# A graph network on one core: one-hot rows made as compared words, thirteen blocks kept in the weights stage, short stages joined

## The diff under test

In the gate stage a row of a one-hot matrix is no longer compared byte by byte with 128 fp32 positions. The position is divided into a quarter (position >> 2, compared in bf16 with 0..31) and a byte (position & 3), for which a 32-bit word is prepared whose value has the fp8 one in that byte; the product of both fills 32 words. In the weights stage 13 blocks stay in SBUF instead of 4 slots in turn, the second pass takes the kept blocks first, and the write of the table is issued inside the stage. The first loads and gathers of the two cold loops move into the stage of sums. The cold loops, the regrouping of the windows (now TensorE products instead of DRAM) and the elu form one stage. The first norm, the norm before the second layer and the last norm with its time rows and loads are one stage each.

```diff
-                dve.tensor_tensor(to[:, i % HB, a:b, :], along(c["iota"][:], b - a), bc(loc[:, i % 2, a:b], P), ALU.is_equal,
-                                  saturate=False).then_inc(s_hot, 1)
+                link(dve.tensor_scalar(byte[:], loc[:], 3, None, ALU.bitwise_and))
+                link(dve.tensor_scalar(word[:, at], byte[:], float(2 ** 26), float(531 * 2 ** 21), ALU.mult, ALU.add))
+                link(dve.tensor_scalar(loc[:], loc[:], 2, None, ALU.arith_shift_right))
+                link(dve.tensor_copy(quarter[:, at], loc[:]))
...
+                    dve.tensor_tensor(same[:, m % 2, 0:b - a, :], along(count[:], b - a),
+                                      bc(quarter[:, i % 2, v, a:b], W4), ALU.is_equal).then_inc(s_same, 1)
...
+                    dve.wait_ge(s_same, m + 1)
+                    to = (hot_s if side == "s" else hot_d)[:, i % HB, a:b, :].bitcast(I32)
+                    dve.tensor_tensor(to, same[:, m % 2, 0:b - a, :], bc(word[:, i % 2, v, a:b].bitcast(F32), W4), ALU.mult
+                                      ).then_inc(s_hot, 1)
...
+    R = 13
+    ORDER = list(range(J - R, J)) + list(range(J - R))
+    EARLY = 2
-    hotT = m.sb("we_hotT", [P, 4, NW, P], F8)
+    hotT = m.sb("we_hotT", [P, R, NW, P], F8)
...
-            for x in range(2 * J):
+            for j in range(J):
+                if j >= R:
+                    sp.wait_ge(s_laid, NR * (j - R + 1))
+                load(j, j % R)
+            for y in range(R, J):
+                sp.wait_ge(s_got, y - R + 1)
+                load(ORDER[y], SLOT[y])
...
+            pool.wait_ge(s_table, 16)
             for k in range(NW):
                 pool.indirect_dma_start(far[:, k].rearrange("p n f -> p (n f)"), None, table,
...
+            act.dma_start(table.rearrange("(b p) w -> p b w", p=P), hp[:].rearrange("p b i f -> p b (i f)")).then_inc(s_table, 16)
...
-                sp.dma_start(moved[WIN[k]:WEND[k], :], acc[0:WEND[k] - WIN[k], k, :]).then_inc(s_out, 16)
-            sp.wait_ge(s_out, 16 * NW)
-            sp.dma_start(sums[:], moved.rearrange("(b p) w -> p b w", p=P)).then_inc(s_back, 16)
+                        ins = pe.matmul(ps[:, 6 + g, H1 * j:H1 * j + H1], wide[0:w, at:at + P], acc[0:w, k, :], start=(k == ks[0]),
+                                        stop=(k == ks[-1]))
...
-    time_rows(nc, ps, a, te)
+        last_nodes(nc, Memory(nc, ctx), ps, a, te, x, h, tmp, kept, w_in)
-    layer_norm(nc, "ln3", x[:], h[:], tmp[:], relu=True)
-    send(nc, "load3", [(kept, x[:]), (w_in[:, 0, :], a["W_in"])])
```

More of the change, by code:

```diff
@@ L772, in _ @@
             link(dve.tensor_copy(trips, count[:]))
[L775 to L805, removed]
@@ L808, in turn @@
[L808 to L826, removed]
@@ L829, in times @@
[L829 to L849, removed]
@@ L1127, in gate_edges @@
     names = ["near", "at", "hot", "turned", "copied", "rows", "emb", "prod", "msg", "rest", "split2", "sum", "added",
-             "link", "second", "back"]
+             "link", "second", "back", "same"]
     with stage(nc, "gate", *names, *[f"rec{k}" for k in range(HB)], *[f"outh{k}" for k in range(HB)], "outt0", "outt1",
@@ L1348, in _ @@
             link(dve.memset(gate[:], 1.0))
+            link(dve.tensor_copy(count[:], c["iota"][:, 0:W4]))
             at_nodes(0)
             dve.wait_ge(s_at, 4)
-            for n in range(NM):
-                one_hot(0, n)
+            for n in range(0, NM, 2):
+                same_quarter(0, range(n, n + 2))
+                one_hots(0, range(n, n + 2))
             for u in range(U + 4):
@@ new lines, in sum_edges, with _ @@
+def sum_edges(nc, c, ps, m, cold, acc, x, h, tmp, recip):
+    MIXED = 12
+    PB = 10
+    touch = lambda b: [k for k in range(NW) if WIN[k] < P * (b + 1) and WEND[k] > P * b]
+    assert all(touch(b) == [FINE + b - MIXED] for b in range(MIXED, NB)) and all(k < FINE for b in range(MIXED) for k in touch(b))
+    wide = m.sb("se_wide", [P, 3 * P])
+    groups = [range(a, min(a + PB, MIXED)) for a in range(0, MIXED, PB)]
+    of_group = lambda g: ps[:, 6 + g, 0:H1 * len(groups[g])].rearrange("p (b f) -> p b f", f=H1)
+    n = len(ColdSums.SEMS)
+    with stage(nc, "sum_edges", "wide", "done", "moved", "step", "low", "exp", *[f"{k}_{i}" for i in range(2) for k in ColdSums.SEMS]
+               ) as (block, s_wide, s_done, s_moved, s_link, s_low, s_exp, *sems):
+        for i, one in enumerate(cold):
+            one.signals(*sems[n * i:n * i + n])
+        @block.sync
+        def _(sp):
+            for one in cold:
+                one.load(sp)
+        @block.gpsimd
+        def _(pool):
+            for a in (0, 2 * P):
+                pool.memset(wide[:, a:a + P], 0.0).then_inc(s_wide, 1)
+            pool.tensor_copy(wide[:, P:2 * P], c["ident"][:]).then_inc(s_wide, 1)
+            for one in cold:
+                one.fetch(pool)
+        @block.tensor
+        def _(pe):
+            for one in cold:
+                one.products(pe)
+            pe.wait_ge(s_wide, 3)
+            pe.wait_ge(s_done, 1)
+            for g, bs in enumerate(groups):
+                for j, b in enumerate(bs):
+                    ks = touch(b)
+                    for k in ks:
+                        w, at = WEND[k] - WIN[k], P - (WIN[k] - P * b)
+                        ins = pe.matmul(ps[:, 6 + g, H1 * j:H1 * j + H1], wide[0:w, at:at + P], acc[0:w, k, :], start=(k == ks[0]),
+                                        stop=(k == ks[-1]))
+                ins.then_inc(s_moved, 1)
+        @block.scalar
+        def _(act):
+            for one in cold:
+                one.exps(act)
+            act.wait_ge(s_low, 1)
+            act.activation(tmp, tmp, ACT.Exp).then_inc(s_exp, 1)
+        @block.vector
+        def _(dve):
+            for one in cold:
+                one.softmax(dve)
+            dve.sem_inc(s_done, 1)
+            link = Link(dve, s_link)
+            rest = slice(MIXED, NB)
+            link(dve.tensor_scalar(recip[:, rest], acc[:, FINE:NW, H], 1e-30, None, ALU.max))
+            for g, bs in enumerate(groups):
+                dve.wait_ge(s_moved, g + 1)
+                link(dve.tensor_scalar(recip[:, bs[0]:bs[-1] + 1], of_group(g)[:, :, H], 1e-30, None, ALU.max))
+            link(dve.reciprocal(recip, recip))
+            dve.tensor_tensor(h[:, rest, :], acc[:, FINE:NW, 0:H], bc(recip[:, rest], H), ALU.mult)
+            for g, bs in enumerate(groups):
+                s = slice(bs[0], bs[-1] + 1)
+                link(dve.tensor_tensor(h[:, s, :], of_group(g)[:, :, 0:H], bc(recip[:, s], H), ALU.mult))
+            dve.tensor_scalar(tmp, h, 0.0, None, ALU.min).then_inc(s_low, 1)
+            dve.wait_ge(s_exp, 1)
+            link(dve.scalar_tensor_tensor(h, h, 0.0, tmp, ALU.max, ALU.add))
+            link(dve.scalar_tensor_tensor(x, h, -1.0, x, ALU.add, ALU.add))
@@ L2171, in weigh_edges @@
+def weigh_edges(nc, c, ps, m, lists, table, w1, w1_2, sel, off, nmax, prob, spill_src, far, hotT_next, hot_next,
+                hp):
     RG = [range(k, min(k + 8, NW)) for k in range(0, NW, 8)]
@@ L2173, in weigh_edges @@
     J = NB + 1
-    hotT = m.sb("we_hotT", [P, 4, NW, P], F8)
+    R = 13
+    ORDER = list(range(J - R, J)) + list(range(J - R))
+    SLOT = [j % R for j in ORDER[:R]] + [j % R for j in ORDER[:J - R]]
+    LOADS = [(J - 1 - n) // R + 1 for n in range(R)]
+    EARLY = 2
+    hotT = m.sb("we_hotT", [P, R, NW, P], F8)
     sparts = m.sb("we_sparts", [P, J, 3, KT], BF16)
@@ L2226, in _ @@
                         pe.matmul(ps[:, bank, 0:P * len(half)], off[:],
[L2227 removed]
+                                  hotT[:, j % R, half[0]:half[-1] + 1, :].rearrange("p k e -> p (k e)"), start=True, stop=False)
                         for n, k in enumerate(half):
@@ L2233, in _ @@
             pe.wait_ge(s_max, 1)
[L2234 to L2238, removed]
+            for y in range(J):
+                if y >= R:
+                    pe.wait_ge(s_in[SLOT[y]], 16 * (LOADS[SLOT[y]] + 1))
+                if y >= 2:
+                    pe.wait_ge(s_shift, 2 * y - 3)
                 for k in range(NW):
-                    ins = pe.matmul(ps[:, 4 + j % 2, 3 * k:3 * k + 3], hotT[:, x % 4, k, :], mparts[:, k, :], start=True,
+                    ins = pe.matmul(ps[:, 4 + y % 2, 3 * k:3 * k + 3], hotT[:, SLOT[y], k, :], mparts[:, k, :], start=True,
                                     stop=True)
@@ L2250, in _ @@
                 act.copy(rows[:, j % 2, :], turned_bank[0:3 * KT, :]).then_inc(s_rows, 1)
-            for j in range(J):
-                act.wait_ge(s_shift, 2 * j + 2)
-                act.activation(prob[:, j, :], shift[:, j % 2, :], ACT.Exp).then_inc(s_prob, 1)
+            for y, j in enumerate(ORDER):
+                act.wait_ge(s_shift, 2 * y + 2)
+                act.activation(prob[:, j, :], shift[:, y % 2, :], ACT.Exp).then_inc(s_prob, 1)
         @block.vector
@@ L2284, in _, with gather_sums @@
             weight = lambda j: w1[:, j, 0:NW] if j < NB else w1_2
```

(142 more changed lines are left out.)

418 lines of the change are left out of this document (212 added, 206 removed).

## What the kernel has to compute

```python
x = x + L0(relu(x)...)            # gated message sum and norm, then four attention rounds
x = x + L1(norm(x))               # softmax over each node's edges, sum of weighted rows, elu
x = x + L2(norm(x))               # five propagation steps
x = x + L3(norm(x), time rows)    # three convolutions

# L0, its first part
gate = silu(edge_attr @ F1W + F1b) @ F2W + F2b + (ei * (ej @ adapt)).sum(-1)
msg  = gate * h[dst] * (cw * mj)[:, None]
h    = _ln(h + segment_sum(msg, src) / tot, gn, bn)
# L1
ex  = exp(logits - seg_max[dst]);  a = ex / segment_sum(ex, dst)[dst]
rst = segment_sum(soft_label[src] * a[:, None], dst);  elu(rst)
```

## Where the time went without the edit

| | |
|---|---|
| median of three runs | 5735.73 us (5726.5 to 5742.05) |
| profiled execution's own time | 5728.73 us |
| its span in the profile | 5727.1 us |
| PE, DVE, ACT, POOL busy | 74%, 66%, 47%, 47% |
| mean granted TensorE clock | 0.795 |
| gate stage | about 1380 to 2062 us |
| second layer up to its elu | about 4180 to 4730 us |
| last layer's norm and time rows | about 5075 to 5106 us |

### Profiler output for the unedited kernel

How to read it: one execution, slowest core, us unless ns; L and a number is a source line. 1 busy time by engine, 2 the same in 40 slices (tenths; PEclk the granted TensorE clock), 3 DMA queues, 4 the chain that set the end, 5 groups by cost and what they waited for, 6 DMA issues and landing times. The chain is left out here.

```text
span 5727.1 us, 187973 instructions
## 1 busy us (share of the span) xinstructions
PE 4227.5 (74%) x78577; PEld 3558.0 (62%) x78577; DVE 3781.4 (66%) x9024; ACT 2668.1 (47%) x8230; POOL 2690.5 (47%) x2711
## 2 busy tenths in 40 slices
PE   6677776652666648985997799599838756978887
PEld 3333443331555538984996699489725745977786
DVE  6555565554999967985996799489758436445244
ACT  3222222211666647984996699489700324101310
POOL 2666666675766626772774477277620430000000
PEclk7555556655999969996997899699858877988897
DMA  9222222224776746644662665366444525000000
GB/s 353 53 56 56 59 57 57 56 65 103 187 206 184 198 112 171 177 131 105 176 175 68 162 177 165 71 175 178 111 55 158 184 78 214 3 9 4 4 4 10
DMA packets 523731, 653.70 MB, mean 114 GB/s; under 512 B 321088, under 2 KB 349188, under 8 KB 519637
## 3 DMA queue, kind: packets, MB, share of 16 engines
q1 hardware_dynamic: 486165, 591.29, 36.8%
q0 software_dynamic: 34176, 48.89, 3.7%
q10 hardware_dynamic: 2496, 0.98, 0.1%
HBM read 460.88 MB, written 180.09 MB: 112 GB/s over the span
## 5 line engine op out<-in xcount | busy, mean ns | idle before, releaser
L299 POOL DMA_INDIRECT edges<-sb_bk_rec,sb_bk_pos x782 | 791.0, 1011 | 504.6 <-issue 225.3
L1644 ACT ACTIVATE sb_at_val<-banks,sb_at_prob 128x49 f32<-128x49 f32 x3800 | 778.8, 347 | 32.3 <-PE banks L1569 25.5
L1692 DVE CUSTOM_DVE_ANT_0 sb_at_left<-banks,sb_at_others 128x512 f32<-128x512 f32 x1000 | 643.7, 659 | 96.3 <-PE banks L1550 89.8
L1529 PE MATMUL banks<-sb_near,sb_at_hotT_d 128*128 128x49 bf16 x11100 | 621.9, 185 | 35.8 <-issue 10.8
L1531 PE MATMUL banks<-sb_queryp,sb_at_hotT_s 128*128 128x49 bf16 x11400 | 637.3, 185 | 9.4 <-issue 9.1
L1529 PEld LDWEIGHTS banks<-sb_near,sb_at_hotT_d 128*128 128x128 fp8e4 x11100 | 567.3, 96 | 44.0 <-issue 33.9
L1531 PEld LDWEIGHTS banks<-sb_queryp,sb_at_hotT_s 128*128 128x128 fp8e4 x11400 | 563.2, 96 | 12.7 <-issue 11.6
L1486 POOL TENSOR_TENSOR sb_at_key<-sb_at_key,sb_at_attr 128x400 f32<-128x400 f32 (+1 forms) x400 | 373.2, 933 | 358.3 <-ACT sb_at_key L1617 341.4
L1627 ACT ACTIVATE sb_at_others<-sb_at_hotT_s,sb_at_minus_big 128x1536 bf16<-128x1536 fp8e4 (+2 forms) x400 | 534.0, 1335 | 2.7 <-DVE sb_at_tops L1692 2.7
L1493 POOL TENSOR_TENSOR sb_at_val<-sb_at_val 128x490 f32<-128x490 f32 (+1 forms) x400 | 387.5, 969 | 65.8 <-ACT sb_at_val L1644 64.4
L1495 POOL TENSOR_TENSOR sb_at_val<-sb_at_val 128x490 f32<-128x490 f32 (+1 forms) x400 | 386.0, 965 | 31.4
(11 more groups left out here) (743 smaller groups left out, 10660.7 us busy)
## 6 DMA issues: line engine op xcount, KB each, us to landing
edges<-sb_pad SPq DMA_DIRECT2D x95, 460.0 KB
sb_gt_rec<-edges SPq DMA_DIRECT2D x25, 1748.0 KB
sb_at_attr<-attr SPq DMA_DIRECT2D x100, 400.0 KB
sb_at_attr<-attr SPq DMA_DIRECT2D x100, 360.0 KB
sb_at_hot_s<-rows_src SPq DMA_DIRECT2D x100, 320.0 KB, 3.7
sb_we_hotT<-rows_dst_t SPq DMA_DIRECT2D x52, 592.0 KB, 3.9
sb_at_hotT_s<-rows_src_t SPq DMA_DIRECT2D x96, 320.0 KB, 3.5
sb_at_hotT_d<-rows_dst_t SPq DMA_DIRECT2D x96, 320.0 KB, 3.2
```

Of the source, the lines that this page charges most:

```text
L299: pool.indirect_dma_start(list1, bass.IndirectOffsetOnAxis(pos[:, t:t + 1], 0), rec[:, k, j, :], None).then_inc(sent[k], 16)
L1529: pe.matmul(ps[:, 0, H1 * j:H1 * j + H1], where, what, start=(n == 0), stop=(n == 2))
L1644: ins = act.mul(val[:, v % VB, j, 0, :], ps[:, 5, H1 * j:H1 * j + H1], prob[:, i % 2, k:k + 1])
L1692: dve.tensor_tensor_reduce(left[:, x % 2, 0:n], ps[:, 3 + x % 2, 0:n], others[:, w % 2, ks[0] - first:ks[-1] + 1 - first, :].rearrange("p ...
```

## Expected

The prediction took VectorE to bound the gate stage, busy 583 of 646 us. Its terms, 95 + 22 + 19 + 18 + 13 + 5 = 172 us off, less some 10 us for new waits, gave 5573 us, range 5510 to 5640.

## Timing with the edit

New time over old: 0.9845, so faster.

The kernel after takes 5642.69 us (median of four, 5640.99 to 5661.64) against 5738.89 us, the median of now four executions of the kernel before; the ratio is 0.9845, 95% interval 0.9823 to 0.9866. It is about 96 us less where about 162 were forecast (172 less 10), and lies 3 us above the stated range.

A forecast was written before the change was run, and what follows sets the result against it.

The forecast's parts named there:

- The gate falls from 26 to about 22 us a block, 95 us: Gate stage, bound by VectorE: cheaper one-hot comparisons shorten each block from 26 to about 22 us, 95 us over 25 blocks.
- 6.2 and 2.5: Gate block on VectorE: 6.2 us for half the elements at 1.3 ns, 2.5 us for eight more instructions and four short ones.
- the next limit: Gate stage: at about 22 us a block the DMA engines, near 0.85, come close.
- A quarter of the elements in two passes: Gate one-hots: each goes through VectorE twice with a quarter of the elements, half the elements at 1.3 ns, 6.2 us.
- Half of the loads saves 22 us in the weights' second pass: Weights stage, second pass of 53 us: 13 of 26 blocks kept, so half of the loads are needed, 22 us less.
- The joined stages: Stages outside the gate: waits, copies and barriers go; 19 us before weights, 18 cold loops, 13 last norm, 5 first norm.
- Table and norm before the weights: Before the weights stage: the table's write is no longer waited for, the norm's copies and barriers go, 19 us.
- cold loops and windows: First cold load to last window's row, 51 us: earlier first loads and fp32 products replacing the DRAM round trip save 18 us.
- last norm with its time rows: Last norm: it hides its weights' loads and time rows, 13 us.
- first norm: First norm: gives 5 us.
- It could end slower, at 5760 us: Gate's product slow beside GpSimd, early loads lengthening the weights' start: about 5760 us; chance of over 0.3% slower 0.03.

## Afterwards

### Why the prediction missed

**"The gate falls from 26 to about 22 us a block, 95 us": wrong, and the main cause of the miss.** The gate stage fell from 684 to 664 us. Two things took the other 75. The larger is that the new short VectorE instructions were priced as if GpSimd did not work beside them.

The first is the size of VectorE's own saving. The forecast took 12.3 us of comparisons down to 8.5 in a block, 3.8 less (its own terms, 6.2 and 2.5, add up to 8.7); VectorE's work in a block fell by 1.6, from 23.1 to 21.5 us. Over 25 blocks the missing 2.2 us are 55 us. The old comparisons had taken 11.7 in an average block, and the new passes take 9.7 plus 1.1 for the four short instructions that prepare them, 0.9 less. The other 0.7 came from the sum that forms the gate: it used to meet GpSimd's delayed work, and fell from 0.50 to 0.41 us and from 0.58 to 0.46.

The forecast's price fits the new form undisturbed: with GpSimd's subtractions cut to one group of a message the two passes took 7.3 us a block and the four short instructions 0.8. But its 12.3 us for the old comparisons was read with GpSimd at work; with the same cut they took 10.9. Like for like, with GpSimd's work cut in both, the change takes 2.8 us a block off VectorE (21.28 to 18.44), some 71 us and not 95. GpSimd at full work costs VectorE 3.0 us a block in the new form and 1.8 in the old, and that difference takes the saving from 2.8 to 1.6. A 384-element product takes 0.87 us in place of 0.56. In the trace of the kernel before, one 1.75 us comparison ran straight through and GpSimd was the one that waited (1.84 us for a subtraction that takes 0.6 to 0.9 elsewhere); two short ones leave GpSimd a turn in between, and the second of them pays. With the compare pass left out, the product that then came first kept its 0.55 us beside GpSimd at full work, and a second short product right behind a first was stretched from 0.35 to 0.75 us.

The Trainium skill's page "SBUF — State Buffer", section "Who interferes with whom", states that a VectorE instruction with two SBUF inputs contends with a GpSimd instruction that reads SBUF, and that whoever issues first holds the shared ports for the whole instruction. The trace agrees: the compare begins first and runs its 0.55 us, GpSimd's 0.92 us follow, and the product's 0.92 us end after them, while VectorE's next instruction, which reads PSUM, is not stretched.

The second is VectorE's idle time, which grew from 2.2 to 3.0 us a block, 20 us. About half of that is the wait for ScalarE's embeddings (1.4 to 1.8), the end of the ring from the one-hots through TensorE's turn and ScalarE's copies back to VectorE's message; the rest lies in gaps for which the traces name no such wait, in a block that has 12 more VectorE instructions. The wait hides part of any saving on VectorE. With ScalarE's scaling cut to one instruction, the same change of comparisons was worth 42.6 us and not 19.6. That is an upper bound of 23 us for what the wait hides, because VectorE's work in the old form grew by 0.5 us a block, about 12 us, with that cut: its gate's sum, 0.50 us before and 0.41 where GpSimd's work is cut, took 0.60. With the compare pass left out altogether the stage fell by only 53 us, VectorE was busy 73%, and its wait for the embeddings had grown to 5 us a block. The forecast compared each engine's busy share with the stage and named the DMA engines as the next limit; it did not follow the ring, in which no engine is full.

Neither cause accounts for the miss alone. With GpSimd's work cut the change of comparisons was worth only 7.5 us (about 17 at equal clock, an estimate), since the wait for the embeddings then took 3.1 us of each block; with GpSimd's subtractions and ScalarE's scaling both cut it was worth 43, the most in any combination, and never 95. Why 43 and not the 70 by which VectorE's work then differed stays open: the DMA engines were at 0.90 there, and no run tested them. TensorE's clock did not take the gain: in blocks with a granted clock of 1.00 it was 0.8 us, from 25.8 to 25.0, as on average.

**"A quarter of the elements in two passes": right as arithmetic.** The compare has bf16 on both sides and still takes 0.55 us for 384 elements, as long as the undisturbed product into 32-bit words. The Trainium skill's page "VectorE: DVE Perf Modes", section "What auto-detection actually checks", states that the doubled rate needs every tensor in 16 bits with a step of one; the quarter is repeated along its last dimension, and the trace agrees, as no doubling shows.

**"Half of the loads saves 22 us in the weights' second pass": mis-sized, 7 us.** The 53 us of the forecast included the end of the first pass; the second pass itself took 45.5 us, with the DMA engines at 0.92. With 13 loads fewer it took 38.3 us at a DMA share of 0.72, with TensorE's granted clock at 0.50 (1.2 GHz) in both kernels' second pass. TensorE's waits for the loads, 14.3 us before, went, but five waits of 10.8 us in total came in for which the trace names no releaser; with TensorE's 27 us of work they fill the pass. What TensorE waited for ahead of the pass's products, before and then after:

```profile
PE banks L2240 <- DMA sb_we_hotT<-rows_dst_t: 14.3, 21, 1.7
PE banks L2240 <- issue: 0.8, 1, 0.8
```

```profile
PE banks L2260 <- issue: 10.8, 5, 3.1
```

No run tested that part alone, so the cause of these waits stays open.

**The joined stages: close to the forecast.** Table and norm before the weights 19 us (forecast 19), cold loops and windows 21 (18), last norm with its time rows 16 (13), first norm 6 (5). Together they are worth 62 of the 87 us that the stages sum to: by these stage times the change is faster mainly through waits for DMAs and barriers that went, not through the one-hots. With the old comparisons put back and all else as changed, the kernel took 5676.53 us against 5749.04 of the kernel before in the same session, so the parts outside the gate are worth some 70 us; no run took one joined stage back alone.

**"It could end slower, at 5760 us": did not happen.** The gate's product was slowed by GpSimd, as was feared, but not to the point of costing more than the comparison; and the weights' first pass took 191.0 us both times.

### What to carry to other kernels

Price an instruction where it will stand, the old and the new one alike: if another engine shares its ports, cutting one long instruction into two short ones gives that engine a turn in between, and the saving may go to it (here 2.4 of 9.7 us a block, against 0.8 of 11.7 in the old form). Before counting a saving on the busiest engine, read what its remaining idle time waits for; an engine at 91% with a wait of 1.4 us a block on a ring had little room before the ring took over. Serial DMAs, round trips through DRAM and barriers between short stages were the safest savings here: four such terms came within 4 us of their forecast.

### What the runs showed of the hardware

In the weights' first pass, while GpSimd issued 37 gathers one after another, TensorE, ScalarE and VectorE stood nearly still, although as far as the trace shows their data was there (ScalarE's copy began 37 us after the product that it reads). TensorE's longest wait for ScalarE's copy, before and then after:

```profile
PE banks L2226 <- ACT sb_we_rows L2250: 46.9, 24, 37.0
```

```profile
PE banks L2246 <- ACT sb_we_rows L2271: 34.6, 23, 25.2
```

The change moved the gathers from 4218 to 4263 us before to 4214 to 4259 us after, some 30 us later within the pass, and the stall moved with them. TensorE's longest wait is 12 us shorter after, but three more of 9.7, 2.9 and 2.8 us without a releaser stand just ahead of it, about 40 us in all; the reduces' wait without a releaser in the trace stayed at 35 and 36 us in total. What holds the engines up was not tested. The whole stall is still there, and the pass took 191.0 us both times.
